# Second layer norm folded into centred weights and a factor on y, x2 from PSUM in one operation, and a new order with own shifts at both ends

### What is the reference?

```python
# x, ctx: (64, 128, 256); per batch element 128 channels x 256 positions
x = x + tanh(g_xattn) * xattn(layernorm(x, axis=-1), ctx)     # 8 heads of 16, rotary on half, softmax, Wo
x = x + tanh(g_ffn) * ffn(layernorm(x, axis=-1), W_fc, W_proj)

def layernorm(x): return (x - mean(x)) / sqrt(var(x) + 1e-5)
def ffn(x, W_fc, W_proj):
    h = square(relu(einsum('bsd,fd->bsf', x, W_fc)))           # 256 -> 1024
    y = einsum('bsf,df->bsd', h, W_proj)                       # 1024 -> 256
    mem, spikes = 0, 0
    for _ in range(5):
        reset = mem - 1 > 0
        mem = 0.9 * mem + y - reset
        spikes += (mem - 1 > 0)
    return spikes / 5
```

### Which lines change?

- The feed-forward weights are centred once: TensorE multiplies them with a matrix of 1/256, VectorE subtracts the result. The products of unnormalised `x2` with these weights are those of the centred `x2`. As relu and square turn a positive factor r into r^2, the deviation becomes the factor 1/(var + eps) on y, applied when ScalarE copies y from PSUM, in two halves. `xn2` and its GpSimd power are gone; VectorE makes the inverse.
- The gate is multiplied into Wo once (`wo_gated`); `x2` is made from PSUM by one VectorE operation. `attn` on ScalarE and the addition on GpSimd are gone.
- The order table has new slots, and the first four and last four units have shifts of their own (`FIRST`, `LAST`, `place`). Waits for a shared bank go through `take`, which waits for the last reader that the bank's previous user named.

```diff
+def take(eng, held, sem, value):
+
+
+    if held:
+        wait(eng, *held)
+    held[:] = sem, value
...
 SCHEDULE = {
-    "q": [6], "k": [5], "v": [17],
-    "max": [9, 12, 18, 24, 28, 33, 39, 48, 52, 54, 54, 57, 58, 61, 62, 65], "turn_max": [66],
-    "score": [12, 15, 18, 18, 26, 28, 37, 51, 52, 56, 63, 64, 67, 67, 70, 71],
-    "v_product": [41, 66, 72, 80], "wo": [67], "turn": [40], "fc": [52, 53, 56, 60],
-    "proj": [61, 68, 69, 75, 84, 85, 95, 104], "q_out": [3], "k_out": [1], "part1": [13],
-    "part2": [36], "v_out": [10], "ctx_high": [39], "xn_high": [60],
-    "exp": [8, 8, 10, 10, 11, 14, 25, 29, 34, 48, 55, 55, 59, 60, 67, 70], "u_out": [58, 73],
-    "attn": [63], "xh": [17], "relu": [41, 41, 45, 52], "square": [41, 44, 51, 64],
-    "high": [43, 48, 63, 69], "y_out": [28], "ctx_low": [46], "rs1": [24], "scaled": [9],
-    "rope": [24], "rest1": [24], "part3": [25], "gated": [60], "x2": [72], "rs2": [19],
-    "low": [39, 39, 71, 77], "stats1": [25], "norm1": [55], "xn_low": [56], "turned": [4, 6],
-    "take_max": [6, 7, 7, 8, 8, 14, 16, 27, 28, 34, 37, 46, 49, 52, 53, 54], "max_parts": [56],
-    "recip": [23], "stats2": [4], "norm2": [12], "xl": [19], "count": [26, 27, 31, 44, 46, 60],
-    "load_x": [5], "load_ctx": [10], "load_residual": [16], "stack": [60, 68], "stack_max": [61],
-    "move_sums": [12], "move_v": [22], "put_sums": [40], "spread_sums": [44], "store": [63],
+    "q": [8], "k": [7], "v": [21],
+    "max": [16, 17, 20, 23, 26, 28, 44, 44, 49, 53, 59, 59, 60, 60, 64, 65], "turn_max": [65],
+    "score": [16, 16, 19, 20, 24, 26, 28, 44, 45, 52, 61, 64, 65, 67, 68, 69],
+    "v_product": [54, 65, 80, 80], "wo": [68], "turn": [35], "fc": [48, 48, 55, 59],
+    "proj": [63, 66, 69, 71, 77, 88, 105, 105], "q_out": [4], "k_out": [0], "part1": [23],
+    "part2": [32], "v_out": [16], "ctx_high": [33], "xn_high": [59],
+    "exp": [11, 12, 14, 14, 19, 19, 20, 31, 42, 46, 53, 58, 58, 58, 61, 62], "u_out": [59, 76],
+    "xh": [22], "relu": [34, 40, 51, 53], "square": [36, 42, 55, 63], "high": [42, 46, 59, 71],
+    "y_out": [30], "ctx_low": [71], "rs1": [44], "scaled": [28], "rope": [29], "rest1": [39],
+    "part3": [52], "gated": [58], "x2": [56], "low": [57, 67, 77, 78], "stats1": [17],
+    "norm1": [43], "xn_low": [60], "turned": [1, 6],
+    "take_max": [3, 7, 8, 8, 8, 8, 16, 25, 32, 32, 38, 39, 39, 39, 40, 41], "max_parts": [47],
+    "recip": [16], "stats2": [10], "inverse2": [29], "xl": [13], "count": [23, 26, 28, 34, 41, 52],
+    "load_x": [4], "load_ctx": [22], "load_residual": [102], "stack": [45, 61], "stack_max": [47],
+    "move_sums": [12], "move_v": [8], "put_sums": [35], "spread_sums": [35], "store": [58],
...
+EDGE = 4
+FIRST = {
+    "q": (-7, 0, -1, 0), "k": (-2, -49, -5, 0), "v": (-10, -11, -9, -9), "max": (-35, -1, -1, 3),
+    "turn_max": (-27, -1, 1, 3), "score": (0, -1, 0, -2), "v_product": (-4, -11, -11, -10),
...
+LAST = {
+    "q": (6, 0, 4, 4), "k": (-1, -1, 1, 2), "v": (1, 1, 0, -14), "max": (0, 0, 0, -4),
...
+def place(k, ahead, step, n):
+
+
+    slot = (k - ahead) * SLOTS + SCHEDULE[step][n]
+    if k < EDGE and step in FIRST:
+        slot += FIRST[step][k]
+    if k >= UNITS - EDGE and step in LAST:
+        slot += LAST[step][k - UNITS + EDGE]
+    return slot
+
+
+def due(i, s, ahead, step, n=0):
+
+    k = i + ahead - SCHEDULE[step][n] // SLOTS
+    for k in (k, *range(EDGE), *range(UNITS - EDGE, UNITS)):
+        if 0 <= k < UNITS and place(k, ahead, step, n) == i * SLOTS + s:
+            return Unit(k)
+    return None
...
-                    if u := due(at, s, -1, "x2"):
-                        wait(pool, attn_out, u.count(1, 1))
-                        wait(pool, xr_in[u.par], u.pair_count(16, 16))
-                        wait(pool, fo_done, u.count(1, -1))
-                        nc.gpsimd.tensor_tensor(
-                            x2[u.par][:, :, :], xr[u.par][:, :, :],
-                            attn[:, :].rearrange("p (b t) -> p b t", b=NB), ALU.add
-                        ).then_inc(x2_done, 1)
-                    if u := due(at, s, -2, "rs2"):
-                        inverse_deviation(u, mv2, ve2, rs2, mv2_done, ve2_done, rs2_done, xn2_done)
 
...
-                if i == -1:
-                    act.wait_ge(s_split, 2)
-                if i == 0:
-                    act.wait_ge(s_bias, 1)
...
+                    if u := due(i, s, -3, "y_out"):
                         wait(act, proj_mm, u.count(FCH, FCH))
                         wait(act, count_step, u.count(STEPS, 0))
-                        nc.scalar.activation(y_sb[:, :], y_bank[:, :], ACT.Copy).then_inc(y_out, 1)
-                    if u := due(at, s, -2, "xh"):
+                        wait(act, iv2_done, u.count(1, 1))
+                        for b in range(NB):
+                            last = nc.scalar.activation(y_sb[:, b * T:(b + 1) * T], y_bank[:, b * T:(b + 1) * T],
+                                                        ACT.Copy, scale=iv2[u.par][:, b:b + 1])
...
-                    if u := due(at, s, -1, "attn"):
-                        wait(act, wo_mm, u.count(1, 1))
-                        wait(act, x2_done, u.count(1, 0))
-                        nc.scalar.activation(attn[:, :], ga[:, :], ACT.Identity,
-                                             scale=gate_x[:, :], bias=bias_o[:, :]).then_inc(attn_out, 1)
...
+                    nc.vector.tensor_scalar(wo_gated[:, :], wo_sb[:, :], gate_x[:, :], None, ALU.mult
+                                            ).then_inc(s_wo, 1)
...
+                    dve.wait_ge(s_mean, 1)
+                    for n in range(2):
+                        for f in range(2):
+                            cols = wfc_sb[:, n, f * 512:(f + 1) * 512]
+                            nc.vector.tensor_tensor(cols, cols, score_bank[f][:, :], ALU.subtract
+                                                    ).then_inc(s_centred, 1)
...
+                    if u := due(i, s, -1, "x2"):
+                        wait(dve, wo_mm, u.count(1, 1))
+                        if u.k == 0:
+                            dve.wait_ge(s_bias, 1)
+                        wait(dve, xr_in[u.par], u.pair_count(16, 16))
+                        wait(dve, fo_done, u.count(1, -1))
+                        wait(dve, xt_mm, u.count(1, -1))
+                        nc.vector.scalar_tensor_tensor(
+                            out=x2[u.par][:, :, :], in0=ga[:, :].rearrange("p (b t) -> p b t", b=NB),
+                            scalar=bias_o[:, :], in1=xr[u.par][:, :, :], op0=ALU.add, op1=ALU.add
+                        ).then_inc(x2_done, 1)
+                    if u := due(i, s, -2, "stats2"):
                         wait(dve, x2_done, u.count(1, 1))
-                        wait(dve, xn2_done, u.count(1, 0))
+                        wait(dve, ve2_done, u.count(1, 0))
                         statistics(u, x2[u.par], st2, mv2, st2_done, mv2_done)
-                    if u := due(at, s, -2, "norm2"):
-                        wait(dve, xt_mm, u.count(1, 0))
-                        normalize(u, xn2, x2[u.par], mv2, rs2, rs2_done, xn2_done)
-                    if u := due(at, s, -2, "xl"):
+                    if u := due(i, s, -2, "inverse2"):
+                        wait(dve, mv2_done, u.count(1, 1))
+                        wait(dve, iv2_done, u.count(1, 0))
+                        wait(dve, y_out, u.count(1, -1))
+                        nc.vector.tensor_scalar(ve2[:, :], mv2[:, :, 1], EPS, None, ALU.add).then_inc(ve2_done, 1)
+                        wait(dve, ve2_done, u.count(1, 1))
...
+                    pe.wait_ge(s_ffn, 32)
+                    pe.wait_ge(s_const, 4)
+                    for f in range(2):
+                        for n in range(2):
+                            last = nc.tensor.matmul(score_bank[f][:, :], mean_sb[:, :],
+                                                    wfc_sb[:, n, f * 512:(f + 1) * 512],
+                                                    start=(n == 0), stop=(n == 1))
+                    last.then_inc(s_mean, 1)
+
+            in_ga, in_gb = [], []
...
             def project_q(u):
                 wait(pe, xn_lo_done, u.count(1, 1))
-                wait(pe, attn_out, other(u, -4).count(1, 1))
-                wait_peeled(u, relu_done, other(u, -5).count(FCH, FCH))
-                wait_peeled(u, v_out, other(u, -2).count(1, 1))
+                take(pe, in_ga, q_out, u.count(1, 1))
                 project(ga, 0, xn_hi, xn_lo).then_inc(q_mm, 1)
 
             def project_k(u):
                 wait(pe, ca_lo_done, u.count(1, 1))
-                wait(pe, mr_done, other(u, -2).count(1, 1))
-                wait_peeled(u, k_out, other(u, -1).count(1, 1))
+                take(pe, in_gb, k_out, u.count(1, 1))
...
             def project_out(u):
+                if u.k == 0:
+                    pe.wait_ge(s_wo, 1)
                 wait(pe, on_done, u.count(1, 1))
```

(158 more changed lines are left out.)

121 lines of the change are left out of this document (70 added, 51 removed).

### Where does the old version spend its time?

One profiled execution on the slowest core, in us unless ns is written; L12 is line 12 of the kernel. 1 busy time (PEld: TensorE's weight loads), 2 busy tenths in 40 slices (PEclk: granted clock), 3 DMA queues, 4 the chain that ended last, 5 costly groups with the idle time before them and its releaser, 6 DMA issues.

```text
span 996.2 us, 22160 instructions
## 1 busy us (share of the span) xinstructions
PE 897.6 (90%) x7874; PEld 693.0 (70%) x7874; DVE 822.0 (83%) x1453; ACT 722.0 (72%) x1283; POOL 700.7 (70%) x485
## 2 busy tenths in 40 slices
PE   1687999999999999999999999999999999999986
PEld 0243677777777777777777777777777777777766
DVE  4898798888889888888988888899888888986524
ACT  2256877777877787787778778877877787776763
POOL 1546778777777877777787777778777777872343
PEclk9779999999999999999999999999999999999999
DMA  5434444344434534443444444335444433533110
GB/s 152 111 97 125 115 119 124 104 120 113 105 103 114 130 101 118 111 116 99 109 130 106 115 122 114 94 103 130 112 111 124 110 97 101 128 94 92 44 47 22
DMA packets 168642, 106.57 MB, mean 107 GB/s; under 512 B 25590, under 2 KB 160086, under 8 KB 168534
## 3 DMA queue, kind: packets, MB, share of 16 engines
q1 hardware_dynamic: 168534, 105.17, 40.6%
HBM read 36.11 MB, written 8.91 MB: 45 GB/s over the span
## 4 chain that ended last, share of the span: by engine, by line
DVE 31%; POOL 20%; PE 17%; issue 15%; ACT 10%; SPq 3%; DMA 1%; POOLq 0%; ACTq 0%; DVEq 0%
DVE cnt L635 13%; DVE mx L674 11%; POOL hid_lo L405 6%; POOL qk L275 6%; PE u_bank L852 4%; PE score L837 3%; PE max L825 3%; POOL x L438 2%; POOL scaled L266 2%; PE y_bank L890 2%; POOL rs L399 2%; DVE st L608 2%; ACT xh L529 2%; ACT xn_hi L491 2%; ACT hidden L472 2%
## 5 line engine op out<-in xcount | busy, mean ns | idle before, releaser
L550 ACT ACTIVATE probs<-score 128x512 f32<-128x512 f32 x512 | 289.6, 594 | 102.1 <-PE score L837 102.1
L674 DVE TENSOR_REDUCE mx<-max 128x2 f32<-128x512 f32 x512 | 331.0, 681 | 28.4 <-PE max L825 26.8
L405 POOL TENSOR_TENSOR hid_lo<-hidden,hid_hi 128x512 fp32r<-128x512 f32 x128 | 200.8, 1569 | 158.7 <-ACT hid_hi L478 157.9
L825 PE MATMUL max<-stack 96*128 96x256 bf16 x1024 | 198.1, 281 | 31.1 <-DVE mx L674 30.6
L837 PE MATMUL score<-stack 99*128 99x256 bf16 x1024 | 176.6, 275 | 1.4 <-DMA stack<-mparts 1.4
L890 PE MATMUL y_bank<-wproj_hi,hid_hi 128*128 128x256 f32 x512 | 169.4, 331 | 0.0
L687 DVE TENSOR_TENSOR turned<-qk,sin_sb 32x1024 f32<-32x1024 f32 x64 | 96.9, 1515 | 70.1 <-ACT qk L496 69.0
L635 DVE SCALAR_TENSOR_TENSOR cnt<-y_sb,cnt 128x512 f32<-128x512 f32 x128 | 146.1, 1142 | 0.5
L890 PE MATMUL y_bank<-wproj_hi,hid_lo 128*128 128x256 f32 x512 | 143.3, 280 | 0.0
L890 PE MATMUL y_bank<-wproj_lo,hid_hi 128*128 128x256 f32 x512 | 142.9, 279 | 0.0
L825 PEld LDWEIGHTS max<-stack 96*128 96x128 bf16 x1024 | 74.0, 99 | 98.8 <-DVE mx L674 60.3
(11 more groups left out here) (92 smaller groups left out, 1926.7 us busy)
## 6 DMA issues: line engine op xcount, KB each, us to landing
stack<-parts SPq DMA_DIRECT2D x384, 128.0 KB, 2.5
xa<-in_x SPq DMA_DIRECT2D x32, 256.0 KB, 3.8
ca<-in_ctx SPq DMA_DIRECT2D x32, 256.0 KB, 3.7
xr<-in_x SPq DMA_DIRECT2D x32, 256.0 KB, 2.8
oc<-usb SPq DMA_DIRECT2D x128, 64.0 KB, 2.4
rec<-scratch SPq DMA_DIRECT2D x128, 64.0 KB, 2.2
out<-fo SPq DMA_DIRECT2D x32, 256.0 KB, 2.3
sums<-usb SPq DMA_DIRECT2D x128, 4.0 KB, 2.1
```

The source lines that it names most:

```text
L405: nc.gpsimd.tensor_tensor(hid_lo[:, f, :, :], hid[f % 2], hid_hi[:, f, :, :].bitcast(F32), ALU.subtract).then_inc(lo_done, 1)
L550: nc.scalar.activation(probs[:, n % 8, :, :], score_bank[n % 2][:, :].rearrange("p (n t) -> p n t", n=2), ACT.Exp, scale=1.0 / D ** 0.5).t ...
L674: nc.vector.tensor_reduce(mx[u.par][:, :, n // H, n % H], max_bank[n % 2][:, :].rearrange("p (n t) -> p n t", n=2), AX.X, ALU.max, negate= ...
L825: last = nc.tensor.matmul(max_bank[n % 2][:, half * T:(half + 1) * T], q[0:KROWS, half * 128:half * 128 + 128], k[0:KROWS, :], start=True, ...
```

### How long did it take before?

| | us |
|---|---|
| median of 3 runs (lowest, highest) | 1000.24 (997.94, 1000.66) |
| profiled execution, its time | 997.97 |
| profiled execution, its span | 996.2 |
| TensorE (PE) busy | 897.6 (90%) |
| VectorE (DVE) busy | 822.0 (83%) |
| ScalarE (ACT) busy | 722.0 (72%) |
| GpSimd (POOL) busy | 700.7 (70%) |
| mean granted TensorE clock | 0.982 of full speed |

### Did it help?

Run time went up by 7.9%.

The changed kernel took 1080.07 us (median; 1069.48 to 1081.31) against 1000.34 us of the kernel before in the same comparison: a ratio of 1.0785, 95% interval 1.0758 to 1.0813. It is slower by 80 us, where 966 us had been forecast.

What follows compares the result with a forecast made beforehand. The prediction took TensorE to bound the steady part and summed 24 us (normalised x2 wait), 2 us (last unit's chain) and 8 us (start) to 34 us, from 1000 to 966 us, range 946 to 987.

Steps and rivals of the forecast that it cites:

- TensorE bounds the steady part: Between 150 and 850 us TensorE is busy 662.41 of 700 us, against 612.31 for VectorE, at full granted clock.
- The wait for the normalised x2 goes: Transpose before the first feed-forward product: its 22.5 us wait in 24 units goes in all 32 units, 30 us.
- 24 us remain of its 30: Part of the 30 us from the removed x2 wait turns into waits for maxima or other products; 24 us counted.
- VectorE and GpSimd gain slack that keeps TensorE's waits short: GpSimd loses 41.0 us, VectorE 49.4 us but gains a PSUM pass and small inverse; slack, no time by itself.
- 8 us net from the start: First 100 us, TensorE busy 58.97: own shifts fill some, mean products and four subtractions come in; 8 us gained net.
- The 2 us counted for the last unit's chain: The last unit's chain loses its normalisation, the power and ScalarE's pass, for a gain of 2 us.
- The other side: queues that run in order block one another: In the new order each of 32 units grows by 0.3 us, giving 1010 us; chance of slower 0.05.

### Why was the prediction wrong?

**The cause of the measured 80 us is the new order of VectorE's queue, not the new arithmetic.** With the arithmetic kept and the old order put back, the kernel took 992.1 us; with the new order it took 1080.1. Three edits of slots (places in the order table), with all else of the new order kept, brought it to 1000.7 us, 79 of those 88 us. They took out three things that delayed the row maxima, which VectorE takes from two PSUM banks that TensorE fills in turn.

- *The sums behind the values.* The queue that issues DMAs takes some 2.5 us for the four moves of the values; the change put them ahead of the four moves of the sums and put the reciprocal of the sums early on VectorE. From 150 to 850 us VectorE stood there for 39.1 us in 20 units. With the sums first the wait was 1.0 us (250 to 900 us) and the kernel took 1049.7 us.
- *The inverse beside GpSimd.* Its first operation, an addition over 128x2 elements, stood for about 1 us, until a GpSimd operation ended, right ahead of two maxima. Later in the unit it took 356 ns instead of 996, and the kernel took 1045.9 us. With both edits it took 1025.4.
- *Counting passes in a row.* Two of the passes that count spikes followed each other without a maximum, 3.25 us beside GpSimd, right ahead of the inverse. With the other two edits in place, their moving between maxima took all passes from 152.2 to 118.7 us and the kernel from 1025.4 to 1000.7 us. How much of that is the order and how much the shorter passes was not separated.

Each of them delays a maximum; TensorE runs its program in order and waits for it (69.7 us from 150 to 850 us, against 15.1; 39.7 of them at the stretch of two counting passes and the inverse, 4.4 us long on average), and now and then its granted clock falls behind such a stretch: busy 1.72 of 4 us, then 0.59 and 0.56 of full clock for 4 us. The two levels are 1.2 and 2.4 GHz. On average the clock was 0.97 in the steady part, against 1.00 before; it was 0.99 with the sums moved first and 1.00 with the inverse later, where the kernel still took 45.5 us more than before: the clock is not the main part of the loss. The Trainium skill ("TensorE: Matmul & The Clock Gate", Why this matters for your kernels) advises against idle gaps between groups of products for that reason; here no single wait of TensorE for the maxima was longer than 2.1 us, and the clock fell all the same.

The step that failed first is the fourth below: the forecast had the work that GpSimd and VectorE lose keep TensorE's waits short, so that only 6 of 30 us would come back as other waits. TensorE's waits for the maxima alone grew by 55 us.

Step by step:

1. *TensorE bounds the steady part, since it is busy for 662 of 700 us.* True of the kernel before, but the forecast takes from it that VectorE, with 88 of the 700 us to spare, would not hold TensorE up. A TensorE that waits for VectorE in between, with VectorE busy for 612 of 700 us and the maxima spread over the whole unit, has two engines near their limit, and the order decides.
2. *The wait for the normalised x2 goes.* Right: 22.5 us before (150 to 850 us), nothing after, and nothing in the old order with the new arithmetic.
3. *24 us remain of its 30.* Wrong in size, even without the new order: the arithmetic alone gave 8 us. The steady interval fell from 28.94 to 28.44 us, by half of the 0.94 us that the wait had. About as much as the other half came back as a wait that the prediction did not look for, 0.42 us per unit: the bank of the output projection is now emptied by VectorE, late in its queue, instead of by ScalarE, and the projection of q waits for it.
4. *VectorE and GpSimd gain slack that keeps TensorE's waits short.* This is the step that turned the sign. GpSimd's busy time fell by 70 us, but VectorE's rose from 822.0 to 861.6 us. In the old order the same arithmetic needed 809.7 us, 12 less than before: the 49.4 us of normalisation had gone, and 24.0 for x2 and 13.3 for the inverse had come. Nearly all of the 52 us above that are operations that the new order made longer: 23.9 us more for the small addition (31.9 against 8.0), 19.0 for the counting passes (162.6 against 143.6), 8.7 for the low half of the normalised x (30.2 against 21.5). (The 440 ns that the forecast calls the shortest form of the normalisation is its mean on another tile; the shortest is 400.) Busy time of a queue that runs in order is not slack where it stands: 700 us hold 584 us of VectorE work and still VectorE holds up TensorE.
5. *8 us net from the start.* Wrong in sign: the last VectorE operation of the first unit starts at 163.2 instead of 149.7 us. The own shifts do gain 19 us (without them the kernel takes 1099.0 us, and that operation starts at 167.9), but from a worse start. In the old order the new arithmetic costs 6.8 us there. The mean products, which the forecast named but did not price, hold TensorE for 4.6 us of that fill and the four subtractions VectorE for 2.5, and the first score product starts at 55.4 instead of 51.8 us. That this is the reason is an argument; it was not taken out alone. The 2 us counted for the last unit's chain were not measured alone either.
6. *The other side: queues that run in order block one another.* The mechanism was named, and priced at 0.3 us per unit and 1010 us. It was 3.1 us per unit in the steady part. The price had no row of the trace behind it, and the chance given to a slower kernel was 0.05. The diff shows the order of the two DMA groups, and the trace of the kernel before 0.6 us for each issue; that the wait would then land on the maxima took the runs to show.

Not settled: what of the fill (13.5 us, and 18.8 us with the three edits) belongs to the centring, to the shifts or to the slots; and how much of the 88 us is the lower clock rather than the waits ahead of it. An estimate from the mean clock of 0.97 is some 0.03 x 700 = 21 us from 150 to 850 us.

### What carries over to other kernels?

When a change comes with a new order, price the order first: for each engine that runs in order, list the stretches between two operations that the bounding engine waits for, what stands in each, and whether the bounding engine has other work meanwhile. The longest is not always the costly one: here one of 8 us cost no wait and one of 4.4 us cost most. Put a small operation, or one that waits for a DMA, behind such operations and not ahead of them, and when several groups of DMAs share one issuing queue, issue the one first whose reader comes first. An engine with free time on average can still be the limit, and taking work from one engine and giving it to another moves also who empties a bank and when.

### What did the runs show of the hardware?

- Order alone changed the busy time of the same VectorE passes: 128 counting passes of 128x512 took 162.6, 152.2 or 118.7 us, a single one between about 0.67 and 2.6 us, and a 128x2 addition 250 to 1095 ns on average. The additions that took over 0.5 us, 25 of 32 in the changed kernel, all ended within 0.03 us of the end of a GpSimd operation.
- TensorE's granted clock fell to half also in the middle of dense work, with waits of 2.1 us at most: after 4 us in which it was busy for 1.72 us it was at 0.59 and 0.56 for the next 4.
- One issue of a move between buffers occupied the DMA-issuing queue for about 0.6 us (0.58 to 0.62 in nine of ten), so that the order of two groups of four decided over 2.5 us.
